# Attention steps 6 and 7 back to back, step 8 ahead of the weighing, sine product behind the seventh maximum

### What is the reference?

```python
x = x + 0.5 * _L0_ffn_ref(_layernorm(x), ...)       # top 2 of 8 experts
x = x + _L0_attn_ref(_layernorm(x), w_q, w_k, w_v, w_o)
x = x + 0.5 * _L0_ffn_ref(_layernorm(x), ...)

def _L0_attn_ref(x, w_q, w_k, w_v, w_o):             # x: 8 batches, 256 tokens, 128
    q = _apply_rope((x @ w_q.T).reshape(b, s, 16, 8), cos, sin)
    k = _apply_rope((x @ w_k.T).reshape(b, s, 16, 8), cos, sin)
    v = (x @ w_v.T).reshape(b, s, 16, 8)
    att = softmax(einsum('bqhd,bkhd->bhqk', q, k) / sqrt(8))
    y = einsum('bhqk,bkhd->bqhd', att, v).reshape(b, s, 128)
    return y @ w_o.T
```

### Which lines change?

On TensorE, step 6 follows step 5 at once. The swapped queries of batch b + 2 and the shifted placing of b + 1 come behind it, then step 7, and only then the weighing of the first half of the heads and the values of b + 1. ScalarE takes the exponential of step 6 ahead of the shifted copy and that of step 7 ahead of the weighed copy. VectorE takes the maximum of step 6 ahead of the sine product. In the last batch, which has none of the placing, only step 7 moves: it now stands ahead of the weighing. The work is the same.

```diff
@@ TensorE, batch() @@
                     qk(b + 2, p)
                 step(b, p, 5, place_next)
+                step(b, p, 6, place_next)
                 if project_next:
                     qk_swapped(b + 2, p)
                 if tail and not last:
...
                     place_shifted(b + 1, q, 0)
                 else:
                     keep_busy(M1, 2)
-                step(b, p, 6, place_next)
+                step(b, p, 7, place_next)
                 if place_next:
                     pe.wait_ge(qs_ready, 2 * b + 3)
                 weigh(b, p, 0)
...
                     pe.wait_ge(sin_done, b + 3)
                 if place_next:
                     values(b + 1, q)
-                step(b, p, 7, place_next)
                 if b == BATCH - 2:
@@ ScalarE, batch() @@
                 exps(b, 4)
                 exps(b, 5)
+                exps(b, 6)
                 if place_next:
                     copy_shifted(b + 1, 0)
-                exps(b, 6)
+                exps(b, 7)
                 copy_weighed(b, 0)
                 if place_next:
                     copy_values(b + 1, q)
                 else:
                     rows_high(SLOTS)
                     pick(SLOTS)
-                exps(b, 7)
@@ VectorE, batch() @@
                 if place_next:
                     maxima(b + 1, 5)
+                if place_next:
+                    maxima(b + 1, 6)
                 if project_next:
                     rotate_sin(b + 2, p)
-                if place_next:
-                    maxima(b + 1, 6)
```

### What does the profiler show before the change?

One profiled execution on the slowest core, in us unless ns is written; L12 is line 12 of the kernel. 1 busy time (PEld: TensorE's weight loads), 2 busy tenths in 40 slices (PEclk: granted clock), 3 DMA queues, 4 the chain that ended last, 5 costly groups with the idle time before them and its releaser, 6 DMA issues.

```text
span 484.5 us, 10107 instructions
## 1 busy us (share of the span) xinstructions
PE 404.0 (83%) x3102; PEld 321.6 (66%) x3102; DVE 335.9 (69%) x1096; ACT 256.1 (53%) x517; POOL 222.0 (46%) x284
## 2 busy tenths in 40 slices
PE   5766756999899997989998998989887799999810
PEld 4433556989789874666676666655576699998700
DVE  5878353555877778888889898783565655568856
ACT  2422243766555645666675766663754456666500
POOL 5463654677553333324134643243056467545531
PEclk9666777999999998999999999997999789999965
DMA  9710721113211015991000000000102111232331
GB/s 283 271 44 24 223 62 50 45 54 90 66 50 41 28 43 182 314 301 39 1 23 12 20 7 23 12 24 22 45 29 65 40 50 57 65 100 67 94 108 43
DMA packets 33202, 37.78 MB, mean 78 GB/s; under 512 B 5505, under 2 KB 28033, under 8 KB 32753
## 3 DMA queue, kind: packets, MB, share of 16 engines
q1 hardware_dynamic: 28144, 27.36, 19.1%
q0 software_dynamic: 4544, 9.35, 5.4%
q10 hardware_dynamic: 464, 0.44, 0.4%
HBM read 26.71 MB, written 20.36 MB: 97 GB/s over the span
## 4 chain that ended last, share of the span: by engine, by line
PE 41%; DVE 8%; ACT 5%; issue 4%; another core or an unknown queue 1%; DMA 1%; POOL 0%; POOLq 0%; SPq 0%; DVEq 0%; ACTq 0%
PE ps L977 6%; PE ps L800 3%; PE ps L786 3%; PE ps L906 3%; PE ps L773 3%; PE ps L659 2%; DVE ring_lo L1835 2%; PE ps L801 2%; PE ps L986 2%; PE ps L775 2%; PE ps L774 2%; PE ps L861 2%; PE ps L886 2%; ACT stage L1311 1%; ACT ring_lo L1305 1%
## 5 line engine op out<-in xcount | busy, mean ns | idle before, releaser
L1255 ACT ACTIVATE stage<-ps 128x512 f32<-128x512 f32 x78 | 46.7, 599 | 81.0 <-PE ps L775 65.5
L1835 DVE TENSOR_REDUCE ring_lo<-ps 128x4 fp32r<-128x1024 f32 x64 | 78.1, 1220 | 14.8 <-PE ps L895 14.6
L800 PE MATMUL ps<-w_hl,ring_hi 128*128 x234 | 67.3, 356 | 13.5 <-DVE stage L1735 7.1
L1311 ACT ACTIVATE stage<-ps 128x1024 f32<-128x1024 f32 x64 | 65.5, 1023 | 21.2 <-PE ps L906 20.6
L1727 DVE TENSOR_TENSOR ring_hi<-ps,ring_hi 128x512 fp32r<-128x512 f32 x78 | 53.9, 691 | 23.2 <-ACT ring_hi L1262 14.6
L801 PE MATMUL ps<-w_hl,ring_hi 128*128 x312 | 62.3, 241 | 0.0
L500 POOL DMA_INDIRECT sorted_x<-rows,place_at x32 | 32.2, 1007 | 62.5 <-DVE place_at L1545 43.8
L533 POOL DMA_INDIRECT expert_y<-stage x39 | 38.4, 986 | 47.5 <-DVE stage L1735 45.2
L533 POOL DMA_INDIRECT expert_y<-stage,arena x39 | 38.8, 996 | 42.8 <-DVE stage L1735 37.2
L1721 DVE TENSOR_TENSOR bx<-ps,bx 128x128 fp32r<-128x128 f32 x78 | 22.5, 289 | 51.7 <-ACT bx L1237 41.6
L801 PEld LDWEIGHTS ps<-w_hl,ring_hi 128*128 128x128 f32 x312 | 56.3, 199 | 0.0
(11 more groups left out here) (190 smaller groups left out, 961.3 us busy)
## 6 DMA issues: line engine op xcount, KB each, us to landing
sorted_x<-fill SPq DMA_DIRECT2D x8, 1096.5 KB, 17.1
stage<-w SPq DMA_DIRECT2D x16, 256.0 KB, 6.3
y_got<-expert_y SPq DMA_DIRECT2D x24, 128.0 KB, 2.5
stage<-sorted_x SPq DMA_DIRECT2D x39, 64.5 KB
arena<-sorted_x SPq DMA_DIRECT2D x39, 64.5 KB
x_tok<-x SPq DMA_DIRECT2D x4, 256.0 KB, 4.9
sorted_x<-rows,place_at POOLq DMA_INDIRECT x64
stage<-sel SPq DMA_DIRECT2D x1, 1024.0 KB
```

The costliest lines, as they stand in the source:

```text
L800: pe.matmul(both, bg_hi[:, s, c, :], w, start=(c == 0), stop=False, skip_group_check=True)
L1255: act.activation(g_full[:, s, :], ps[:, H_BANK, :], ACT.Gelu).then_inc(g_done, 1)
L1311: act.activation(prob[:, 2 * v:2 * v + 2, :], ps[:, at:at + 2, :], ACT.Exp, scale=SCALE)\
L1835: vec.tensor_reduce(shift_v[:, t, :, 24].rearrange("p (r g j) -> p r j g", r=2, g=2)[:, pair, 2 * jp:2 * jp + 2, :], ps[:, at:at + 2, :].r ...
```

### How fast was the old version?

| | |
|---|---|
| median of 3 runs | 489.04 us (488.77 to 489.18) |
| the profiled execution's own time | 486.64 us, span 484.5 us |
| mean granted TensorE clock | 0.911 of full speed |
| TensorE busy | 404.0 us, 83% of the span |
| VectorE busy | 335.9 us, 69% |
| ScalarE busy | 256.1 us, 53% |
| exponential of a step (L1311) | 64 times, 1023 ns |
| maximum of a step (L1835) | 64 times, 1220 ns |
| plain scores (L895), first to last start | 159.6 to 324.3 us |

### Faster or slower?

The edit cost 2.1% of the run time.

The kernel became slower. The median went from 489.56 us (10 runs, 483.76 to 496.51) to 498.40 us (10 runs, 495.42 to 502.36), a ratio of 1.0213 with a 95% interval of 1.0157 to 1.0269. The profiled executions have spans of 484.5 and 496.5 us. All ratios compare fast executions alone, those within 1.5% of the fastest of their kernel, and beside the first four experiments this leaves out 10 of the 19 executions of the kernel before, so that with the medians of all executions the first of them would stand at 1.007 and not at 1.0150.

A forecast was written before the change was run, and what follows sets the result against it. The prediction took attention to be held by a loop between TensorE and ScalarE, VectorE nearly full; 4 x 0.65 + 2 x 0.3 = 3.2 us lost, batch 6 gains 2, batch 7 loses 1: +2.2, 491.2 us, range 488.2 to 494.2.

The forecast's parts named there:

- the mechanism in the six batches: Batches 0 to 5: step 6 waits for exponential 5, so weighing and placing come 0.86 us later; 3.2 us in all.
- The wait ahead of step 6: On TensorE: step 6 starts at about 278.5, when exponential 5 ends, and the weighing comes 0.86 us later.
- Each batch grows by 0.65 us: Placing 0.86 us later, less 0.19 us gained at the placed copies: 0.65 us a batch, counted for four batches.
- The small gain that the forecast set against the wait: On ScalarE: exponential 7 no longer stands ahead of the placed copies, which gains 0.19 us.
- The VectorE part of the forecast: The sine product behind the seventh maximum delays the rotated queries by 1.2 us, which the later placing hides.
- The first two batches at 0.3 us each: In the first two batches the cosine product ends later beside exponential 5, so each loses only 0.3 us.
- Batch 6 gains 2 us: Batch 6 has no placing at its end and gains about 2 us by the early exponential 7.
- Batch 7 loses 1 us: Batch 7 delays its weighing behind exponential 6 and loses about 1 us.
- The other side: VectorE sets the batch; early eighth maximum empties its queue, earlier exponentials save 0.4 us a batch: 486.5 us; faster 0.22.

The follow-up runs named there:

- the first four experiments: Against the changed kernel: batches 6 and 7 in old order, 1.0150; swapped queries ahead of step 6, 1.0057; sine product first, 1.0160. Against before: only step 6 early, 1.0162.
- the first of them: The changed kernel with batches 6 and 7 put back to the old order; ratio to the kernel before 1.0150 (1.0097 to 1.0204).

### Why was the prediction wrong?

The prediction was 491.2 us, slower by 2.2 us, from 3.2 us lost in batches 0 to 5, 2 us gained in batch 6 and 1 us lost in batch 7. The direction and the mechanism in the six batches were right. The sum is nearly five times too small: the measured ratio is 1.0213, about 10 us. Exponential 5 is ScalarE's exponential of step 5, and a batch's tail is the time from its exponential 5 to the next batch's exponential 0.

**The main cause.** Two orders on TensorE, in different places, cost time, and both put its work behind a wait for an exponential. In the first six batches, step 6 directly behind step 5 makes TensorE wait 1.20 us for exponential 5 with all its other work behind the wait, and the weighing comes 0.91 us later; batches 1 to 5 together took 109.27 us instead of 106.15, at full clock in both. In the last batch, the weighing waits behind step 7 for exponential 6, and from exponential 6 to the first gelu of the second mixture it took 7.56 us instead of 5.29. With the change in batches 0 to 5 alone the kernel ran at 1.0150 of the time before (interval 1.0097 to 1.0204); with it in batches 6 and 7 alone at 1.0119 (1.0063 to 1.0174); with both at 1.0213 (1.0157 to 1.0269). The traces keep the two apart: with the first alone, batches 1 to 5 took 109.33 us and the last batch's stretch 5.29 us; with the second alone, 105.97 and 8.53 us. How the 10 us divide between the two, the ratios are too wide to say.

**The wait ahead of step 6, right.** The prediction said that step 6 starts at the end of exponential 5 and that the weighing follows 0.86 us later than before. Measured in batch 4: 4.29 us from exponential 5 to the weighing instead of 3.38, so 0.91, of which 0.47 is the longer wait (1.20 us and not 0.73) and 0.44 the step itself. With step 7 and exponential 7 put back and step 6 left early, batches 1 to 5 were still 4.4 us longer than before, so the early step 6 is the cost and not the early step 7. With the swapped queries put ahead of the early step 6, the wait was gone and the weighing still came only 0.28 us earlier, since the step then stood between them and the placing.

**Each batch grows by 0.65 us, right in batches 2 to 5 and nearly so in size.** The tails grew by 0.93, 0.77, 0.77 and 0.58 us. The small gain that the forecast set against the wait, 0.19 us from exponential 7 leaving the place ahead of the placed copies, was 0.14 us. The VectorE part of the forecast held as well: with the sine product put back ahead of the maximum the five batches took 109.35 us against 109.27, so its delay is hidden.

**The first two batches at 0.3 us each: a step that failed.** The prediction gave both a small loss because the cosine product, for which TensorE waited before, would end late beside exponential 5 in both. In batch 1 it ends with it, and the tail grew by 0.40. In batch 0 it doesn't: in the kernel before the cosine product started at 192.93 us, 0.73 us ahead of exponential 5, and the swapped queries went out at 193.67, 1.0 us before that exponential ended. That tail was the shortest of all, 8.59 us, and became 10.03, both at full clock. So the first six batches' tails lost 4.9 us and not 3.2. The whole of batch 0 says less, because the clock falls in it in every trace: it took 20.72, 22.20 and 22.71 us in the three kernels with the old order there, with 3.4, 6.8 and 10.2 us at half speed, and 22.50 us with 6.8 in the changed one. With the change the tail hangs on exponential 5 alone and is 10.02 us in all six batches, however early the other inputs are.

**Batch 6 gains 2 us: the term was over-sized, and didn't survive.** In the traces in which this batch's tail ran at full clock, exponential 5 to the next exponential 0 took 9.06 and 9.11 us in the old order and 7.74 us in the new, so the gain is 1.3 to 1.4 us. In the changed kernel half-speed clock from about 328 to 332 us stretched the weighing of that batch, and the tail took 9.22 us. The whole batch went from 21.09 to 20.23 us.

**Batch 7 loses 1 us: the step that failed most.** The prediction saw that the weighing moves behind exponential 6, and that is 1.6 us (2.05 us behind the start of step 6 instead of 0.44). What it left out is the clock. In each of the five kernels with the new order in the last batch, the weighing of that batch took 3.20 to 3.64 us at a granted clock of 0.50 to 0.59; in each of the three with the old order it took 1.93 us at full clock. In four of the five the clock fell between 2.1 us ahead of the weighing and 0.3 us behind its start; in the fifth, with the sine product put back, it had been low for 14 us already. Ahead of the weighing TensorE waits 1.11 and then 0.45 us in the changed kernel, with short steps between. From exponential 6 to the first gelu of the second mixture it was 5.28 to 5.29 us in the old order and 7.42 to 8.61 us in the new. In the changed kernel 1.6 us of order and 1.6 us of clock come in, and 1.0 us goes out, since exponential 7 no longer stands ahead of the first gelu: 2.3 us, and not 1. Up to the first gelu batch 7 was 3.5 us longer in all; the other 1.2 us lie in its steps 0 to 5, which the change leaves as they are. The Trainium skill, "TensorE: Matmul & The Clock Gate", Part 1, "What's actually happening", says that the clock has just the two levels of 1.2 and 2.4 GHz; the 32 matmuls here, 1.93 us at a granted clock of 1.00 and 3.64 us at 0.50, agree.

**What stays open.** That the weighing of the last batch runs at half clock goes with the new order in five kernels against three, one of the five with a clock that fell long before; that the waits ahead of the weighing are the reason was not tried by itself. The forecast had no term for anything behind the attention. The first seven blocks of the second mixture took 25.1 us before and 28.4 us in the changed kernel, with 3.6 us of half-speed clock; with the change in batch 7 alone they took 26.7 us, with the last two batches in the old order 25.95, and with step 7 put back, whose last batch is in the old order too, 27.3. How much of these 3.3 us the change brings, and how much is scatter, the runs don't tell. Nor do they tell why the kernel with the change in batch 7 alone was slower by 1.2% when its last batch explains 3.3 us.

**The other side.** The forecast's strongest way to a faster kernel was that VectorE sets the batch. It doesn't: under the change VectorE was busy for about 1 us more in each of batches 2 to 5 than with the sine product put back (20.35 us against 19.36 in batch 4), and the batch kept its length. The margin is thin: in batch 4 of the changed kernel the eighth maximum ended 0.07 us ahead of the placed copies, for both of which the next step 0 waits.

### What carries over to other kernels?

When two steps of a double chain (matmul, exponential in a single buffer, matmul) are put back to back, the second waits for the exponential of the first, 1.20 us here. Set against it the wait that stood in this place before (0.73 us), and add the step itself (0.44 us), if it stood in the shadow of another wait: the sum is the 0.91 us that was measured. See in each repetition of the loop, the first and the last above all, which input was really late, since a margin read from one batch was wrong in batch 0. Other work put into the gap gives back less than the wait: with the swapped queries there, the wait of 1.20 us was gone and only 0.28 of the 0.91 us came back, because the step was still ahead of the work that the batch waits for, and the swapped queries took 1.06 us ahead of a step and not 0.78. Where TensorE works in short pieces between waits, add a term for the clock to the sum: 32 matmuls at half clock cost 1.6 us here, as much as their later start.

### What did the runs show of the hardware?

A two-element subtraction on VectorE, both of whose inputs are in SBUF, took 0.16 us in the kernel before and 1.19 us in the changed one. Before:

```profile
282.52 0.16 DVE L1500 TENSOR_TENSOR gap<-top 128x2 f32<-128x2 f32 x1
```

The timeline of the changed kernel, GpSimd and VectorE:

```profile
287.18 1.28 POOL L514 TENSOR_TENSOR rot_lo<-arena,rot_hi 128x512 fp32r<-128x512 f32 x1 [2.91 <-DVE rot_hi L1828]
287.29 1.19 DVE L1500 TENSOR_TENSOR gap<-top 128x2 f32<-128x2 f32 x1
```

The same rows with the sine product put back, where VectorE spends that time on a maximum that reads PSUM (L1835):

```profile
288.37 1.22 DVE L1835 TENSOR_REDUCE ring_lo<-ps 128x4 fp32r<-128x1024 f32 x1
288.53 1.28 POOL L514 TENSOR_TENSOR rot_lo<-arena,rot_hi 128x512 fp32r<-128x512 f32 x1 [2.85 <-DVE rot_hi L1828]
...
289.77 0.16 DVE L1500 TENSOR_TENSOR gap<-top 128x2 f32<-128x2 f32 x1
```

In the changed kernel the small instruction ends at 288.48, within 0.03 us of GpSimd's end at 288.46; it was held for about 1.0 us, in each of batches 2 to 5. The maximum beside the same GpSimd instruction keeps its 1.22 us. The Trainium skill, "SBUF — State Buffer", section "Who interferes with whom", states that a VectorE instruction with two SBUF inputs contends with a GpSimd instruction that reads SBUF, that the ports that the two share are an exclusive lock, and that the order of issue decides who blocks; both traces agree. It cost no time here: batches 1 to 5 took 109.27 us with it and 109.35 us without.

A block of matmuls also has no single price: at full clock the four of the swapped queries (L861) let the next matmul start after 0.78 us when it was the placing, which uses all 128 rows, and after 1.06 us when it was a step, which uses 32 rows, each time in at least five batches. Which of the differences between the two counts, no run tells.
